# The order of a step's 205 tasks, written as rules and written as a table

## The edit

The rules that built the list are replaced by the list itself, with the same 205 tasks in other places. Per image, the same instructions and waits are emitted on each engine, in the order of the new list. Both lists leave out tasks of images that don't exist, in the same way.

```diff
+WHOLE_STEP = """
+up.0 lines.0 stats.8 stats.9 stats.10 stats.11 spread.0 down.0 up.1 stats.12 down.1 stats.13 up.2 stats.14
+down.2 up.3 stats.15 y.0 down.3 gn_parts.0 up.4 hot.0 y.1 up.5 down.4 up.6 gn_sums.0 y_out.0 down.5 gn.0 up.7
+down.6 norm.0 norm.1 norm.2 down.7 hot.1 y.2 norm.3 turn.0 turn.1 norm.4 turn.2 turn.3 dft1.0 norm.5 y_end.2
+box.0 norm.6 dft1.1 box.1 y_out.1 turn.4 dft1.2 dft1.3 turn.5 hash.0 box.2 turn.6 y.3 y_out.2 box.3 hash.1
+norm.7 norm.8 spread.1 dft1.4 box.4 norm.9 turn.7 hash.2 load.0 norm.10 y.4 turn.8 dft1.5 norm.11 spread.2
+dft1.6 y_out.3 dft1.7 hash.3 dft1.8 box.5 turn.9 box.6 norm.12 dft1.9 turn.10 hash.4 norm.13 hot.2 norm.14
+norm.15 hash.5 turn.11 box.7 y.5 hash.6 box.8 hash.7 dft1.10 box.9 y_out.4 turn.12 dft1.11 hash.8 turn.13
+box.10 dft1.12 hash.9 turn.14 turn.15 box.11 dft1.13 later_stats.0 dft1.14 hash.10 y.6 box.12 dft1.15 box.13
+up.8 hash.11 hot.3 hash.12 y_end.6 box.14 y_out.5 box.15 hash.13 hash.14 hash.15 t2.0 index.0 up.9
+later_stats.1 down.8 y.7 index_turn.0 spread.3 y_out.6 dft2.0 magnitude.0 down.9 mix.0 up.10 hot.4 y.8 load.1
+magnitude_sum.0 mix.1 down.10 y_out.7 mix.2 up.11 y.9 gate_mean.0 y_out.8 down.11 later_stats.2 up.12
+gate_hidden.0 later_stats.3 y.10 hot.5 gate_weights.0 later_stats.4 down.12 up.13 y_out.9 y_end.10 up.14 y.11
+y_out.10 down.13 up.15 later_stats.5 down.14 coef.0 hot.6 y.12 y_out.11 down.15 load.2 y.13 coef_turn.0
+x1_sum.0 y.14 y_out.12 y_out.13 hot.7 inverse.0 y_end.14 y.15 reload.0 y_out.14 y_last.0 later_stats.6
+later_stats.7 load.3 y_out.15 skip.0 skip.1 ln.0
+"""
...
         def whole_step():
-            up, down, y_, stats = ([(name, q) for q in range(QUADS)] for name in ("up", "down", "y", "stats"))
-            later_stats = [("later_stats", q) for q in range(EARLY_STATS)]
-            order = [("lines", 0)]
...
-            for t in range(QUADS + 4):
-                if 2 <= t < QUADS:
-                    order += [("norm", t)]
-                if 1 <= t <= QUADS:
-                    order += [("turn", t - 1)]
-                if 2 <= t < QUADS + 2:
-                    order += [("dft1", t - 2)]
-                if 3 <= t < QUADS + 3:
-                    order += [("box", t - 3)]
-                if 4 <= t:
-                    order += [("hash", t - 4)]
-                if t % 4 == 3:
-                    order += [y_[2 + t // 4]]
-            order += [up[8], ("t2", 0), ("index", 0), y_[7], up[9], down[8], ("dft2", 0), ("magnitude", 0),
-                      up[10], down[9], y_[8], *later_stats[0:2], up[11], down[10],
-                      ("mix", 0), ("magnitude_sum", 0), ("mix", 1), up[12], ("mix", 2),
-                      ("gate_mean", 0), y_[9], down[11], ("gate_hidden", 0), y_[10], *later_stats[2:4],
-                      ("gate_weights", 0), up[13], down[12], ("coef", 0), y_[11], *later_stats[4:6],
-                      up[14], down[13], ("coef_turn", 0), y_[12], up[15], down[14], *later_stats[6:8],
-                      y_[13], ("inverse", 0), down[15], ("x1_sum", 0), ("reload", 0), y_[14],
-                      y_[15], ("skip", 0), ("skip", 1), ("ln", 0)]
...
-            return order
+            return [(name, int(q)) for name, q in (task.split(".") for task in WHOLE_STEP.split())]
```

More of the change, by code:

```diff
@@ L310, in whole_step @@
-            order += [("norm", 0), ("norm", 1), down[EARLY_MLP - 1]]
-            for t in range(QUADS + 4):
-                if 2 <= t < QUADS:
-                    order += [("norm", t)]
-                if 1 <= t <= QUADS:
-                    order += [("turn", t - 1)]
-                if 2 <= t < QUADS + 2:
-                    order += [("dft1", t - 2)]
-                if 3 <= t < QUADS + 3:
-                    order += [("box", t - 3)]
-                if 4 <= t:
-                    order += [("hash", t - 4)]
-                if t % 4 == 3:
-                    order += [y_[2 + t // 4]]
```

## The program it belongs to

```python
x = x + layer0(_gn(x))      # group norm over 32 groups, then:
def layer0(x):
    pooled = box_3x3(x) / 9.0
    idx = clip(int(abs(pooled).sum(axis=1) * 100) % 1000, 0, 999)      # one index per pixel
    spatial_out = einsum('bhwc,oc->bohw', se_table[idx], se_proj_w) + se_proj_b
    xf_lo = rfft2(x)[:, :, :16, :9]
    mhf_out = irfft2(mix(xf_lo, mhf_wr + 1j * mhf_wi)) + mhf_bias
    mod = sp_table[int(mean(abs(xf_lo)) * 1000) % 500]
    spectral_out = irfft2(xf_lo * (sp_wr + 1j * sp_wi) * mod)
    a, b, c = softmax(gelu(mean(mhf_out) @ gate_w1.T + gate_b1) @ gate_w2.T + gate_b2)
    y = a * spatial_out + b * mhf_out + c * spectral_out + skip_w @ x + skip_b
    yn = layer_norm_of_image(y) * norm_w + norm_b
    return y + mlp_w2 @ gelu(mlp_w1 @ yn + mlp_b1) + mlp_b2
```

## Where the time went without the edit

| | |
|---|---|
| time, median of 3 runs | 3213.51 us (3202.73 to 3219.55) |
| profiled execution, its own time | 3202.0 us |
| its span | 3199.9 us |
| PE busy | 2523.5 us, 79% |
| VectorE (DVE) busy | 2306.5 us, 72% |
| ScalarE (ACT) busy | 1377.6 us, 43% |
| GpSimd (POOL) busy | 1542.2 us, 48% |
| mean granted TensorE clock | 0.914 |

### Its profile

How to read it: one execution, slowest core, us unless ns; L and a number is a source line. 1 busy time by engine, 2 the same in 40 slices (tenths; PEclk the granted TensorE clock), 3 DMA queues, 4 the chain that set the end, 5 groups by cost and what they waited for, 6 DMA issues and landing times.

```text
span 3199.9 us, 47521 instructions
## 1 busy us (share of the span) xinstructions
PE 2523.5 (79%) x16250; PEld 1062.9 (33%) x16250; DVE 2306.5 (72%) x4987; ACT 1377.6 (43%) x2213; POOL 1542.2 (48%) x1556
## 2 busy tenths in 40 slices
PE   4677878788788888888887878787888886578887
PEld 2343333233323333323333333333333321233333
DVE  6666776767777777776777777777777656787887
ACT  3224343334333333334343434343434333788875
POOL 0567464647473737474756565655656571000000
PEclk9788999998989898999898989988989998799999
DMA  8235453636363636363636363635353332499999
GB/s 196 53 73 129 99 141 91 149 86 155 84 153 79 159 81 157 82 150 83 147 83 151 80 152 89 150 91 135 98 131 94 100 82 61 118 300 297 299 293 270
DMA packets 593115, 433.94 MB, mean 136 GB/s; under 512 B 126509, under 2 KB 519725, under 8 KB 585581
## 3 DMA queue, kind: packets, MB, share of 16 engines
q1 hardware_dynamic: 543213, 380.48, 45.0%
q0 software_dynamic: 49664, 50.44, 7.9%
HBM read 285.23 MB, written 145.50 MB: 135 GB/s over the span
## 4 chain that ended last, share of the span: by engine, by line
PE 37%; DVE 33%; DMA 11%; issue 10%; ACT 6%; POOL 1%; SPq 1%; DVEq 0%; POOLq 0%; ACTq 0%
PE p_y L642 6%; DVE arena L1141 5%; PE p_y L624 5%; DMA xs<-x_dram 5%; PE p_up L658 4%; PE p_y L633 4%; DMA x_ring<-in_x 3%; DVE x_ring L1079 3%; DVE turns L1133 3%; PE p_down L668 3%; DMA out<-xs 3%; PE p_box L737 3%; PE p_misc L737 2%; DVE x_ring L1072 2%; DVE bn L1111 2%
## 5 line engine op out<-in xcount | busy, mean ns | idle before, releaser
L585 POOL DMA_INDIRECT gathered<-table_dram,index x1536 | 1521.8, 991 | 594.3 <-issue 463.1
L861 ACT ACTIVATE arena<-p_up,fold 128x512 f32<-128x512 f32 x512 | 370.1, 773 | 524.8 <-PE p_up L658 524.6
L869 ACT ACTIVATE arena<-p_y,weights 128x512 f32<-128x512 f32 x256 | 176.0, 687 | 630.6 <-PE p_y L633 625.5
L658 PE MATMUL p_up<-arena,params 64*128 64x512 f32 x1024 | 344.1, 752 | 100.0 <-ACT arena L861 51.5
L1141 DVE TENSOR_SCALAR arena<-arena,consts 125x1024 f16<-125x1024 f16 x512 | 217.1, 485 | 169.4 <-PE p_y L642 169.4
L642 PE MATMUL p_y<-arena 125*64 125x512 f16 x2048 | 256.3, 394 | 97.3 <-DVE arena L1141 97.3
L624 PE MATMUL p_y<-xs,arena 128*128 128x512 f32 x512 | 305.5, 686 | 0.7 <-ACT arena L869 0.6
L592 POOL DMA_INDIRECT mod<-in_sp_table,small_u x16 | 20.2, 1261 | 522.7 <-DVE small_u L1178 522.7
L1133 DVE TENSOR_TENSOR turns<-arena 128x512 f32<-128x512 f32 x256 | 175.5, 686 | 109.4 <-ACT arena L893 100.3
L668 PE MATMUL p_down<-arena,params 128*64 128x512 f32 x768 | 227.6, 673 | 24.1 <-DVE x_ring L1079 23.3
L837 PE MATMUL p_y<-arena,turns 128*128 128x512 bf16 x768 | 194.1, 405 | 61.6 <-DVE xs L1325 46.0
(11 more groups left out here) (266 smaller groups left out, 3526.9 us busy)
## 6 DMA issues: line engine op xcount, KB each, us to landing
xs<-in_x SPq DMA_DIRECT2D x128, 512.0 KB, 6.8
x_ring<-in_x SPq DMA_DIRECT2D x512, 128.0 KB
out<-xs SPq DMA_DIRECT2D x128, 512.0 KB, 7.7
x_dram<-x_ring SPq DMA_DIRECT2D x224, 256.0 KB
xs<-x_dram SPq DMA_DIRECT2D x56, 1024.0 KB, 9.1
gathered<-table_dram,index POOLq DMA_INDIRECT x1536
arena<-index_dram SPq DMA_DIRECT2D x64, 250.0 KB
waves_dram<-turns SPq DMA_DIRECT2D x256, 36.0 KB
```

Source lines behind the costliest of these rows:

```text
L585: pool.indirect_dma_start(out=gathered[:, slot, r, :], out_offset=None, in_=table_dram, in_offset=bass.IndirectOffsetOnAxis(ap=index[:, th ...
L658: nc.tensor.matmul(p_up[half][:, :], par("up")[rows_h, :], y[rows_h, quad_cols(q)], start=True, stop=True).then_inc(s_up, 1)
L861: nc.scalar.activation(hidden[:, q % 2, half, :], p_up[half][:, :], ACT.Gelu, bias=fold[:, 3:4], scale=fold[:, 2:3]).then_inc(s_hidden, 1)
```

## Timing with the edit

Change in run time: -9.8%.

| | before | after |
|---|---|---|
| time, median of 4 runs | 3211.43 us | 2901.40 us |
| profiled execution, its span | 3199.9 us | 2875.1 us |
| ratio of the times | | 0.902 (0.898 to 0.907) |
| PE busy | 2523.5 us | 2431.9 us |
| DVE busy | 2306.5 us | 2306.4 us |

The kernel became 9.8% faster: 310 us, where the forecast named about 96 and the lower end of its range some 180. The profiled execution took 2877.1 us, the fastest of the four. The other three took 2898.8 to 2905.6 us, at a mean granted clock of 0.933 to 0.934 against its 0.945, so its trace shows a somewhat better execution than the median.

What follows compares the result with a forecast made beforehand. The prediction held the image steps bound by engines standing in fixed order behind tasks without data, none full. Saving 6 us a step, 16 x 6 = 96 us, took 3213.5 to 3117, rounded to 3120 us, range 3030 to 3215.

Steps and rivals of the forecast that it cites:

- a higher clock alone: Rival in the run with hot tasks put back: a TensorE clock falling less often gained; time within 20 us of 2901.
- what bounds: In the sixteen image steps no engine is full; engines stand in fixed order behind tasks whose data is not there.
- GpSimd's stop of 30 us a step at the fetch from the second table: Rival in the follow-up runs: GpSimd set the step; moving the fetch later in the old kernel gives about 2900 us.
- a fifth of DVE's 29 us, 6 us a step: Share of DVE's idle time before compares, residual add, box sums and reloaded input saved: 16 x 6 = 96 us.
- the middle of the pipeline, already dense, gains little: Within the image steps, the middle of the pipeline is already dense and gains little; no size given.
- the reload: Stall behind the reloaded input, 7.04 us in the chain, should shrink; later loads block SyncE less on the y products.
- the fold at the step's boundary stays: PE's wait behind the layer norm's fold at the step's boundary, 3 us a step, stays.
- The slower side: y.0 and up.8 each add 1.5 us a step, reloads wait as before: 48 us lost, 3261 us; slower 0.17.

Runs made afterwards that it cites:

- the table's first part alone: New order up to the task t2, the rest in the order of the old rules, against the kernel before: 3046.3 us, ratio 0.949.
- its second part alone: Order of the old rules up to the task t2, the rest in the new order, against the kernel before: 3102.0 us, ratio 0.966.

## Afterwards

### Why the direction was right and the size was not

**Main cause.** The kernel went from 3211.4 to 2901.4 us. The step lost 23.2 us (164.5 to 141.3) because TensorE and VectorE, each bound to its fixed order, stood less for each other: VectorE's idle time fell from 44.9 to 21.5 us a step with its busy time unchanged (119.7 and 119.8), TensorE's from 30.8 to 13.9. It is the arrangement as a whole that pays. With the table's first part alone (up to the second transform's input) the kernel took 3046.3 us, with its second part alone 3102.0, against 3211.4 before and 2901.4 with both. Inside it, putting back the places of the hot compares costs 189 us and putting back the sequence of norm, transposes, box sums and hash 140 us; yet one hand-made spacing of the compares in the old list took 3230.2 us, and that sequence alone in the old list 3229.9. Neither gained. The rival that a higher clock alone made the gain falls: with the compares put back the kernel took 3090.7 us at mean granted clocks of 0.927 to 0.935, where the new one took 2901.4 us at 0.933 to 0.945.

**Right: what bounds.** The forecast said that no engine was full and that the order was the limit. The unchanged busy time of VectorE, with 23.4 us less idle time, shows it. A rival, that GpSimd's stop of 30 us a step at the fetch from the second table set the time, fell: with the fetch moved back in its queue the old kernel took 3209.6 us.

**Wrong: the term "a fifth of DVE's 29 us, 6 us a step".** The forecast took four waits of VectorE (compares, residual add, box sums, reloaded input), 29 us a step, and let a fifth of them go. The saving measured 23.2 us a step. The share was mis-sized: those four waits fell from 29.7 to 9.1 us a step (compares 10.4 to 0.3, box sums 6.5 to 0.9, reloaded input 5.2 to 0.0, residual add 7.7 to 7.9), over two thirds of them, and 52% of VectorE's whole idle time of 44.9 us went. The fifth rested on nothing in the rows. The rest of the sum was near: the step was 164.5 us long, not 160, and 13 steps are full, not 16, which made the forecast's sum larger and not smaller.

**Wrong: "the middle of the pipeline, already dense, gains little".** It gained most. From the norm's coefficients to the table index the step shrank from 67.5 to 50.4 us, of which 2.6 us is VectorE work that the table does elsewhere. That stretch was not dense: VectorE was idle in 17.7 of 67.4 us, 9.3 of them ahead of the compares of the hot quads 2 and 6, which waited for TensorE's picks, and 6.6 ahead of the box sums. After the change 3.2 us are left. The waits for box sums and compares stood in the forecast's own rows.

**Half right: the reload.** The wait for the reloaded input did vanish, from 5.2 us a step to nothing. It was ascribed to the later loads, at which SyncE would block for less time on the y products. SyncE did: 27.7 us a step before, 5.6 after. But with the loads put back in the table, where SyncE blocked for 15.9 us a step, the kernel lost 119 us and the reload still did not wait; what waited was VectorE, 9 us a step, for a copy of the index, which in the table stands behind the place to which the first load went back. What took the reload's wait away is not isolated: with the table's first part alone it was 4.1 us a step, with its second part alone 2.2 us, so neither removes it by itself.

**Right: the fold at the step's boundary stays.** TensorE waits 3.1 us a step for it, before and after.

**Not foreseen: the clock and the next bound.** TensorE's busy time fell by 6.3 us a step for the same matmuls, at a granted clock of 0.96 in place of 0.92 of full speed, that is more of the time at the upper of its two levels (in the middle stretch 1.00 in place of 0.92). No run holds the clock and changes the order, so its share stays open; an estimate of its direct part from these numbers is at most 6.3 of the 23.2 us, and less in a usual execution of the new kernel, whose mean clock was 0.934 and not the 0.945 of the profiled one. And the table ran into GpSimd, whose part of the chain that ended last was 1% before and 41% after; with the fetch from the second table moved later the new kernel took 2855.7 us, 46 us less.

The Trainium skill, in Perfetto Trace Analysis, section "Identifying the Most-Contended Engine", takes the engine of highest occupancy as the one to work on first, and calls occupancy a fair measure of how near VectorE, ScalarE and GpSimd are to their limit. The trace of the kernel after disagrees on the second point: GpSimd is busy 70% of the steady steps, VectorE 85% (TensorE, for which the page wants other measures, 90%), and yet a move in GpSimd's queue alone gains 1.6%. The 0.30 us between its gathers and the stop at the fetch count as idle there.

**The slower side** that was named was late tasks at the first quad of the output (y.0) and at the MLP's ninth quad (up.8), whose hidden half waits for the last box sums. At up.8 the wait is there: ScalarE stands for the box sums for 36.7 us in 11 steps, 3.3 us each, where the kernel before had no such wait. It cost nothing that shows, as TensorE is busy for 49.3 of the 50.3 us around it. At y.0 no new wait was found.

### What to carry to other kernels

Where no engine is full, the idle time of the busiest in-order engine is the most that a new order can take away at one clock: here TensorE's 30.8 us a step, of which 16.9 went, with another 6.3 from shorter matmuls. A smaller share needs a reason from the rows: name the waits that the new order removes. Take the period from an instruction that occurs once a step. The idle time in front of a group of instructions is not the price of that group: moving it away can hand the same wait to the next instruction (compares down 54 us, residual add up 82 us), and undoing single moves of a good order cost 189, 140 and 119 us where the whole had gained 310. The last of these has a cause of its own, a copy that came to stand behind a load. Judge an order as a whole, and after a gain look at once for the engine whose queue has become the chain, even one that is busy only 70%.

### What the runs showed of the hardware beyond that

A gather of 128 table rows holds GpSimd for a median of 0.94 us, before and after (means 0.99 and 1.01 us), and is followed by 0.30 us that the profile gives to issue. So the stream runs at one in 1.25 us at best and one in 1.31 us on average, and a step's 96 gathers take 120 to 126 us of the 141.3. The Trainium skill, in DMA: Bandwidth & Descriptors, section "Latency and other measured facts", puts the first byte of a DMA issued from GpSimd at about 1 us, from the emission in software. The 0.94 us of engine time is of that size, though the trace does not show when the first byte moved, and the 0.30 us between two gathers come on top.

Over the profiled executions the granted clock was higher where TensorE stood less: 0.96 and 0.95 in the steady steps of the two fastest kernels, where it was idle 14 and 11 us a step, and 0.89 to 0.92 in the four slowest, where it was idle 31 to 32 us. Which of the two brings the other no run separates.
